# Small PSUM tiles in a bank of their own, single-bank maxima, and a last part with one batch a slot

## The chip, the cores and the metric

The kernel runs on one core of a Trainium2 chip. The metric is the device time of one execution in microseconds. TensorE (PE) multiplies matrices into PSUM, which has eight banks of 512 float32 per partition. VectorE (DVE), ScalarE (ACT) and GpSimd (POOL) work on the results, and SyncE (SP) issues most of the DMA transfers. Each engine runs its own list of instructions in order, and waits on semaphores where it needs another engine's work.

## The reference

Input `x` is 8 batches x 512 tokens x 128 features. Cut to what matters:

```python
xn = layernorm(x)                                  # no scale, no bias
# s: attention, 16 query heads of width 8 on 8 key/value heads, plus a memory part
q, k, v = xn @ Wq, xn @ Wk, xn @ Wv
probs = softmax(q4 @ k4.T / sqrt(8))               # per batch and head, 512 x 512
a_dot = probs @ v4
a_mem = (elu(q) @ memory) / (elu(q) @ memory_norm)
s = a_dot * (1 - w) + a_mem * w                    # w = sigmoid(memory_weight)
# g: mixture of experts, 8 experts, hidden width 512, the best 2 of each token
h = gelu(xn @ w1[e].T + b1[e])
y = sum over the 2 experts of gate * (h @ w2[e].T + b2[e])
out = x + s * silu(y)
```

## The kernel before

A front part loads `x`, normalises it, projects it, chooses the experts, and scatters each token's row into slots in DRAM (`x_slots`), twice, with 64 indirect DMAs on GpSimd (L564). After that comes one long loop, which this text calls the middle and the last part.

The loop runs over slots k from -11 to 257, and every engine has a function `slot(k)` with its own share of slot k. The engines are not held together slot by slot: only semaphores tie them. Attention is cut into 32 units (4 heads of one batch each), and a unit into 8 pairs (128 rows x 2 heads). The feed-forward part is cut into 20 blocks of 512 slots, one every 10 slots of the loop from slot 21.

- `scores(k)` on TensorE: two matmuls (L967) for the maxima of pair k + 11, and two (L974) for the exponentials of pair k. VectorE reduces the first two to row maxima, `neg_max` (L815), in one instruction over two banks; ScalarE turns the others into `probs` (L668). ScalarE's tiles are in a ring of three single banks, 4 to 6.
- `turn_maxima(u)`, at k = 8u - 3: the unit's maxima are transposed (L981). VectorE splits them into `m_hi` (L823) and `m_lo` (L825), and SP writes both into `q_stack` by DMA (`maxima_rows`, L467). The scores of slot 8u wait for these rows (`m_rows`).
- `turn_output(u)`, at k = 8u + 9: the unit's output is transposed (L988). VectorE divides it into `o_tmp` (L830, L834), and GpSimd adds it to `att` (L585). There is one `o_tmp`, so VectorE waits for the addition before (`att_ready`).
- `turn_rows(n)` at slot 21 + 10n (L996, copied by ScalarE at L681), `hidden(n, f)` one slot later (L1007, read by VectorE at L840, then Gelu on ScalarE), and `result(n, q)` (L1018, read by VectorE at L849) in slots 33 + 10n + 2q. The last block's four results are in slots 223 to 226.
- `sums` in even slots (L1030): `probs` times the values.
- `second_part(n)` on SP loads the second weights and `b2_rows` of block n.

TensorE's order in a slot is scores, turn_maxima, turn_output, turn_rows, the first hidden tile, sums, the other hidden tiles, result. VectorE's order is maxima, turned maxima, output, hidden, result, and in the last part silu and product.

VectorE's tiles all pass through one ring. `readers()` numbers them in the order in which VectorE reads them; `vector_bank` gives each a pair of banks, 0 and 1 or 2 and 3, in turn; `free_vector` lets TensorE write a tile once the reader two before it is done:

```python
def vector_bank(*item):
    return 2 * (VECTOR[item] % 2)
def free_vector(*item):
    if VECTOR[item] >= 2:
        pe.wait_ge(vector_free, VECTOR[item] - 1)
```

The last part: at slot 230 (`RELOAD`) SP waits until all results are stored and loads the two partial results of four batches (L487), and at slot 238 those of the other four. From slot 236 GpSimd adds them (L597), one batch every second slot. ScalarE takes the tanh (L686) at slots 240, 242 and so on, and VectorE does silu (L861) and the product with `att` (L870) one slot later. GpSimd adds `x` (L605) after its last slot for seven batches, VectorE for the eighth (L882), and SP stores the batches.

## Time and profile before

| | |
|---|---|
| runs, median (lowest to highest) | 683.78 us (683.52 to 685.32), 3 runs |
| profiled execution, its own time | 684.34 us |
| its span in the trace | 682.5 us |
| TensorE busy | 526.0 us (77%), granted clock 0.935 on average |
| VectorE busy | 496.3 us (73%) |
| ScalarE busy | 432.0 us (63%) |
| GpSimd busy | 220.2 us (32%) |
| maxima (L815) | 256 instructions, 1225 ns each |
| middle, 400 to 450 us | PE busy 43.06 us, DVE 37.48, ACT 35.21 |

The time of the profiled execution is a little more than its span; the rest lies around the span. Busy shares are averages over the front, the middle and the last part. A row of the timeline gives the start in us from the start of the span, the duration, the engine, the line, the operation with its output and input, how many instructions were merged, and in brackets how long the engine had been idle and what ended that. "PEclk" is TensorE's granted clock as a share of 2.4 GHz.

### The profile page before, as it was taken

How to read it: one execution, taken by the hardware profiler on the slowest of the kernel's cores; microseconds unless marked ns; L12 is line 12 of the kernel's file. 1: busy time of each engine (PE TensorE's matmuls, PEld its weight loads, DVE VectorE, ACT ScalarE, POOL GpSimd, SP SyncE). 2: the span in 40 equal slices, each digit the busy share in tenths (PEclk: the TensorE clock that was granted, in tenths of full speed). 3: DMA queues.
4: the chain of work that ended last, by engine and by line, in shares of the span. 5: the costliest groups of instructions: out<-in, count | busy, mean ns of one | idle time of the engine just before them, and what ended most of it. 6: DMA issues, size and time to landing. Idle time of an engine off the chain costs nothing.

```text
span 682.5 us, 10883 instructions
## 1 busy us (share of the span) xinstructions
PE 526.0 (77%) x3444; PEld 265.1 (39%) x3444; DVE 496.3 (73%) x828; ACT 432.0 (63%) x723; POOL 220.2 (32%) x270
## 2 busy tenths in 40 slices
PE   0848557587888888988888889888898888877671
PEld 0814222133444444444444444444444444433220
DVE  5586787677677777777777777777777677757965
ACT  2525406558477767776777677667767676766871
POOL 3417757700123312331233123302321331123544
PEclk9968957989899999999999999999999999979975
DMA  9707644232213423343332234232342433301703
GB/s 269 233 7 229 180 140 111 84 104 69 72 55 112 121 67 98 95 111 98 94 106 86 74 102 127 62 87 64 113 119 68 112 84 91 88 30 46 220 16 108
DMA packets 69798, 70.83 MB, mean 104 GB/s; under 512 B 15984, under 2 KB 49008, under 8 KB 69744
## 3 DMA queue, kind: packets, MB, share of 16 engines
q1 hardware_dynamic: 65136, 60.65, 32.2%
q0 software_dynamic: 4608, 9.51, 4.2%
q8 instruction: 28, 0.46, 0.3%
q14 instruction: 26, 0.21, 0.1%
HBM read 45.85 MB, written 23.74 MB: 102 GB/s over the span
## 4 chain that ended last, share of the span: by engine, by line
PE 50%; DVE 22%; POOL 9%; issue 7%; DMA 4%; SPq 4%; ACT 3%; POOLq 0%; DVEq 0%
PE ps L1030 15%; DVE neg_max L815 15%; PE ps L967 13%; PE ps L1007 10%; POOL x_slots L564 9%; PE ps L1018 9%; DMA b_rows<-in_b_experts 2%; DVE h_f L840 2%; PE ps L908 1%; ACT probs L668 1%; DVE att L870 1%; SPq L426 1%; DMA xs<-in_x 1%; DMA x_slots<-xn,slots 1%; DVE xnT L861 1%
## 5 line engine op out<-in xcount | busy, mean ns | idle before, releaser
L668 ACT ACTIVATE probs<-ps 128x512 f32<-128x512 f32 x512 | 277.8, 595 | 185.5 <-PE ps L974 185.1
L815 DVE TENSOR_REDUCE neg_max<-ps 128x2 f32<-128x1024 f32 x256 | 312.6, 1225 | 61.4 <-PE ps L967 52.4
L967 PE MATMUL ps<-k_rot,q_stack 32*128 32x512 f32 x512 | 133.9, 521 | 53.4 <-DVE neg_max L815 28.2
L1030 PE MATMUL ps<-probs,v_pair 128*32 128x512 f32 x1024 | 143.3, 633 | 1.2 <-ACT probs L668 1.2
L974 PE MATMUL ps<-q_stack,k_rot 32*128 32x512 f32 x512 | 133.2, 515 | 2.1 <-ACT probs L668 2.1
L1018 PE MATMUL ps<-scratch,h_f 128*128 128x128 f32 x640 | 94.3, 292 | 32.7 <-DVE neg_max L815 26.5
L967 PEld LDWEIGHTS ps<-k_rot,q_stack 32*128 32x128 f32 x512 | 50.9, 191 | 176.4 <-issue 96.6
L1018 PEld LDWEIGHTS ps<-scratch,h_f 128*128 128x128 f32 x640 | 79.6, 195 | 54.2 <-DVE neg_max L815 35.9
L585 POOL TENSOR_TENSOR att<-att,o_tmp 128x128 f32<-128x128 f32 x31 | 14.8, 477 | 243.9 <-DVE o_tmp L834 243.8
L576 POOL DMA_INDIRECT y_tokens<-y_rows,y_ids x80 | 78.1, 976 | 33.4 <-issue 18.3
L1007 PE MATMUL ps<-x_cols,scratch 128*128 128x256 f32 x320 | 83.2, 398 | 1.5 <-ACT x_cols L681 0.9
L840 DVE TENSOR_TENSOR h_f<-ps,bias 128x512 f32<-128x512 f32 x80 | 55.2, 690 | 37.9 <-PE ps L1007 36.0
L1007 PEld LDWEIGHTS ps<-x_cols,scratch 128*128 128x128 f32 x320 | 55.9, 189 | 35.2 <-DVE h_f L840 23.2
L564 POOL DMA_INDIRECT x_slots<-xn,slots x64 | 62.9, 983 | 19.6 <-issue 18.9
L974 PEld LDWEIGHTS ps<-q_stack,k_rot 32*128 32x128 f32 x512 | 49.0, 188 | 10.5 <-ACT probs L668 9.0
L849 DVE TENSOR_TENSOR y_rows<-ps,b_rows 128x128 f32<-128x128 f32 x80 | 23.0, 287 | 38.6 <-PE ps L1018 38.1
L570 POOL CAST y_ids<-x_rows 128x4 uint32<-128x4 f32 x20 | 3.7, 187 | 114.3 <-DVE y_rows L849 114.3
L660 ACT ACTIVATE h_f<-h_f 128x2048 f32<-128x2048 f32 x20 | 38.2, 1911 | 0.2
L1030 PEld LDWEIGHTS ps<-probs,v_pair 128*32 128x32 f32 x1024 | 20.6, 110 | 35.9 <-issue 28.1
L988 PE MATMUL ps<-consts,pv_sb 128*128 128x128 f32 x128 | 21.9, 296 | 9.0 <-ACT pv_sb L675 9.0
L661 ACT ACT_TABLE_LOAD x20 | 25.7, 1283 | 0.4
L660 ACT ACT_TABLE_LOAD x20 | 25.7, 1283 | 0.4
(101 smaller groups left out, 391.6 us busy)
## 6 DMA issues: line engine op xcount, KB each, us to landing
scratch<-in_w_experts SPq DMA_DIRECT2D x80, 256.0 KB, 2.5
x_slots<-pads SPq DMA_DIRECT2D x20, 260.0 KB, 5.4
x_rows<-x_slots SPq DMA_DIRECT2D x20, 260.0 KB, 3.0
q_stack<-q_rows SPq DMA_DIRECT2D x128, 36.0 KB
q_rows<-q_split SPq DMA_DIRECT2D x16, 256.0 KB
b_rows<-in_b_experts SPq DMA_DIRECT2D x40, 64.0 KB
xs<-in_x SPq DMA_DIRECT2D x8, 256.0 KB, 4.6
k_rows<-k_split SPq DMA_DIRECT2D x16, 128.0 KB
```

Source lines behind the costliest of these rows:

```text
L564: pool.indirect_dma_start(out=x_slots, out_offset=bass.IndirectOffsetOnAxis(ap=slots[:, k, t:t + 1], axis=0), in_=xn[:, t, :], in_offset=N ...
L576: pool.indirect_dma_start(out=y_tokens, out_offset=bass.IndirectOffsetOnAxis(ap=y_ids[:, n % 2, q:q + 1], axis=0), in_=y_rows[:, q, :], in ...
L660: A.activation(h, h, ACT.Gelu).then_inc(gelu_ready, 1)
L661: A.activation(warm[:, 0:1], eps[:], ACT.Exp)
L668: A.activation(probs[:, t % 8, :], ps[:, scalar_bank("exp", t), :], ACT.Exp, scale=SCALE)\
L815: V.tensor_reduce(neg_max[:, u % 2, 4 * j + c:4 * j + c + 5:4], ps[:, bank:bank + 2, :], AX.X, ALU.max, negate=True).then_inc(vector_free, 1)
L840: V.tensor_tensor(h_f32[:, n % 2, f, :].rearrange("p (h s) -> p h s", h=2), ps[:, vector_bank("hidden", n, f), :].rearrange("p (h s) -> p ...
L967: ins = T.matmul(ps[:, bank + j - j0, :], q_stack[r, u % 4, P * c:P * (c + 1)], k_rot[r, u // 2 % 3, :], start=True, stop=True)
L974: T.matmul(ps[:, scalar_bank("exp", 2 * k + j - j0), :], k_rot[r, u // 2 % 3, P * c:P * (c + 1)], q_stack[r, u % 4, :], start=True, stop=T ...
L1007: ins = T.matmul(ps[:, vector_bank("hidden", n, f), r], w1[:, n % 2, h, P * f:P * (f + 1)], x_cols[:, r], start=True, stop=True)
L1018: ins = T.matmul(ps[:, vector_bank("result", n, q), 0:DM], h_f32[:, n % 2, f, P * q:P * (q + 1)], w2[:, n % 2, q // 2, P * f:P * (f + 1)], ...
L1030: ins = T.matmul(ps[32 * j:32 * j + 32, 7, :], v_pair[:, u // 2 % 2, c, VW * j:VW * j + 32], probs[:, 4 * (c % 2) + j, :], start=(c == 0), ...
```

## The change

VectorE's tiles are divided. Turned maxima, outputs and results get a list of their own (`SMALL`), bank 3, and semaphores `small_full` and `small_free`; TensorE writes such a tile once every earlier one has been read. Maxima and hidden tiles go through a ring of three single banks, 0 to 2. A pair of maxima is now two tiles with two reductions, and TensorE writes both once the bank of the second is free. `o_tmp` has three buffers. `second_part(n)` may be issued up to three slots earlier, which the step of eight slots turns into eight for half of the blocks. In the last part `FINAL` is 238 instead of 240, one batch is taken in each slot instead of every second, the second half of the reload is at slot 234, and GpSimd's last additions (`last_sum`) stand in the slots.

```diff
-RELOAD, FINAL = 230, 240
+RELOAD, FINAL = 230, 238
@@ second_part_at
-        t = MOE_FIRST + MOE_STEP * n + 2
+        t = MOE_FIRST + MOE_STEP * n - 1
         if k == t + (6 - t) % 8:
@@ readers
         if has_pair(k + LEAD):
-            vector["maxima", k + LEAD] = len(vector)
+            for j in range(2):
+                vector["maxima", 2 * (k + LEAD) + j] = len(vector)
-            vector["turned maxima", u] = len(vector)
+            small["turned maxima", u] = len(small)
-            vector["output", u] = len(vector)
+            small["output", u] = len(small)
-            vector["result", *nq] = len(vector)
+            small["result", *nq] = len(small)
@@ vector_bank
-    return 2 * (VECTOR[item] % 2)
+    return VECTOR[item] % 3
@@
-        o_tmp = sb("o_tmp", [P, TPB, 4, DH])
+        o_tmp = sb("o_tmp", [P, 3, TPB, 4, DH])
@@ SyncE, slot
-                if k in (RELOAD, RELOAD + 8):
-                    for b in range(4 * (k > RELOAD), 4 + 4 * (k > RELOAD)):
+                if k in (RELOAD, RELOAD + 4):
+                    for b in range(k - RELOAD, k - RELOAD + 4):
@@ GpSimd
+            def last_sum(b):
+                r = slice(b * TPB, (b + 1) * TPB)
+                pool.wait_ge(f_prod, b + 1)
+                pool.tensor_tensor(att[:, r, :], att[:, r, :], xs[:, r, :], ALU.add).then_inc(fin_ready, 1)
+
             def slot(k):
+                b = k - 3 - FINAL
+                if 0 <= b < BATCH - 1:
+                    last_sum(b)
...
-                if FINAL <= k + 4 and (k - FINAL) % 2 == 0 and (k + 4 - FINAL) // 2 < BATCH:
-                    b = (k + 4 - FINAL) // 2
+                b = k + 2 - FINAL
+                if 0 <= b < BATCH:
@@ ScalarE, slot
-                if k >= FINAL and (k - FINAL) % 2 == 0 and (k - FINAL) // 2 < BATCH:
-                    b = (k - FINAL) // 2
+                b = k - FINAL
+                if 0 <= b < BATCH:
@@ VectorE, slot
-                    V.tensor_reduce(neg_max[:, u % 2, 4 * j + c:4 * j + c + 5:4], ps[:, bank:bank + 2, :], AX.X, ALU.max,
-                                    negate=True).then_inc(vector_free, 1)
+                    for j in (j0, j0 + 1):
+                        t = 2 * i + j - j0
+                        dve.wait_ge(vector_full, VECTOR["maxima", t] + 1)
+                        V.tensor_reduce(neg_max[:, u % 2, 4 * j + c:4 * j + c + 1], ps[:, vector_bank("maxima", t), :],
+                                        AX.X, ALU.max, negate=True).then_inc(vector_free, 1)
...
-                    if u >= 1:
-                        dve.wait_ge(att_ready, u)
-                    V.tensor_tensor(o_tmp[:], o[:, :, :, 0:DH], rden[:].unsqueeze(3).to_broadcast([P, TPB, 4, DH]),
-                                    ALU.mult).then_inc(vector_free, 1)
+                    if u >= 3:
+                        dve.wait_ge(att_ready, u - 2)
+                    V.tensor_tensor(o_tmp[:, u % 3], o[:, :, :, 0:DH], rden[:].unsqueeze(3).to_broadcast([P, TPB, 4, DH]),
+                                    ALU.mult).then_inc(small_free, 1)
...
-                if k >= FINAL and (k - FINAL) % 2 == 1 and (k - FINAL) // 2 < BATCH:
-                    b = (k - FINAL) // 2
+                b = k - 1 - FINAL
+                if 0 <= b < BATCH:
                     silu(b)
@@ TensorE
-                if VECTOR[item] >= 2:
-                    pe.wait_ge(vector_free, VECTOR[item] - 1)
+                if VECTOR[item] >= 3:
+                    pe.wait_ge(vector_free, VECTOR[item] - 2)
+
+            def free_small(*item):
+
+                if SMALL[item] >= 1:
+                    pe.wait_ge(small_free, SMALL[item])
@@ scores
-                    free_vector("maxima", i)
+                    free_vector("maxima", 2 * i + 1)
```

The waits and banks of turned maxima, outputs and results follow from this: `free_vector`, `vector_full` and `vector_free` become `free_small`, `small_full` and `small_free` wherever they stand for one of these.

## Rows read from the trace of the kernel before

**Rows 1.** Page, section 4: chain that ended last, shares of the span by engine.
```profile
PE 50%; DVE 22%; POOL 9%; issue 7%; DMA 4%; SPq 4%; ACT 3%; POOLq 0%; DVEq 0%
```

**Rows 2.** Timeline (columns as explained above), turned maxima beside a result.
```profile
251.53 1.23 DVE L815 TENSOR_REDUCE neg_max<-ps 128x2 f32<-128x1024 f32 x1 [0.20 <-PE ps L967]
...
252.68 0.27 DVE L823 CAST m_hi<-ps 16x128 fp32r<-16x128 f32 x1
...
252.81 1.16 PE L1018 MATMUL ps<-scratch,h_f 128*128 128x128 f32 x8 [1.06 <-DVE neg_max L815]
252.98 0.28 DVE L825 TENSOR_TENSOR m_lo<-ps,m_hi 16x128 fp32r<-16x128 f32 x1
...
253.90 0.50 PE L967 MATMUL ps<-k_rot,q_stack 32*128 32x512 f32 x2
```

**Rows 3.** Timeline, output beside a result.
```profile
245.22 1.16 PE L1018 MATMUL ps<-scratch,h_f 128*128 128x128 f32 x8 [0.39 <-DVE neg_max L815]
245.36 0.29 DVE L834 TENSOR_TENSOR o_tmp<-ps,rden 128x128 f32<-128x128 f32 x1
```

**Rows 4.** Timeline, a result alone in its slot.
```profile
248.18 1.16 PE L1018 MATMUL ps<-scratch,h_f 128*128 128x128 f32 x8
248.28 1.23 DVE L815 TENSOR_REDUCE neg_max<-ps 128x2 f32<-128x1024 f32 x1 [0.21 <-PE ps L967]
...
249.56 0.50 PE L967 MATMUL ps<-k_rot,q_stack 32*128 32x512 f32 x2 [0.23 <-DVE neg_max L815]
```

**Rows 5.** Timeline, VectorE's last hidden read and its next maxima.
```profile
240.06 0.69 DVE L840 TENSOR_TENSOR h_f<-ps,bias 128x512 f32<-128x512 f32 x1 [0.36 <-PE ps L1007]
...
240.67 1.22 DVE L815 TENSOR_REDUCE neg_max<-ps 128x2 f32<-128x1024 f32 x1
```

**Rows 6.** Timeline, two results that wait for the second part.
```profile
172.11 1.13 PE L1018 MATMUL ps<-scratch,h_f 128*128 128x128 f32 x8 [2.11 <-DMA b_rows<-in_b_experts]
...
173.61 1.82 PE L1030 MATMUL ps<-probs,v_pair 128*32 128x512 f32 x8
...
541.26 1.13 PE L1018 MATMUL ps<-scratch,h_f 128*128 128x128 f32 x8 [1.36 <-DMA b_rows<-in_b_experts]
...
542.75 1.07 PE L1030 MATMUL ps<-probs,v_pair 128*32 128x512 f32 x8
```

**Rows 7.** Timeline, end of the scatter and block 0's rows.
```profile
136.69 0.29 DVE L834 TENSOR_TENSOR o_tmp<-ps,rden 128x128 f32<-128x128 f32 x1 [5.05 <-POOL att L585]
...
137.49 0.40 SPq L448 DMA_DIRECT2D x_rows<-x_slots  x1
...
142.14 1.06 PE L996 MATMUL ps<-consts,x_rows 128*128 128x128 f32 x4
```

**Rows 8.** Page, section 6: DMA issues, KB each, median us to landing.
```profile
x_rows<-x_slots SPq DMA_DIRECT2D x20, 260.0 KB, 3.0
```

**Rows 9.** Timeline, the last part.
```profile
628.43 0.42 SPq L487 DMA_DIRECT2D xnT<-y_tokens  x1
...
637.65 0.53 SPq L467 DMA_DIRECT2D q_stack<-m_lo  x1
...
639.42 0.50 PE L967 MATMUL ps<-k_rot,q_stack 32*128 32x512 f32 x2 [0.87 <-DMA q_stack<-m_lo]
...
650.37 0.28 DVE L825 TENSOR_TENSOR m_lo<-ps,m_hi 16x128 fp32r<-16x128 f32 x1
...
659.13 0.68 DVE L861 SCALAR_TENSOR_TENSOR xnT<-xn,xnT 128x512 f32<-128x512 f32 x1
...
660.02 0.63 ACT L686 ACTIVATE xn<-xnT 128x512 f32<-128x512 f32 x1
...
663.87 1.76 DVE L861 SCALAR_TENSOR_TENSOR xnT<-xn,xnT 128x512 f32<-128x512 f32 x1
...
673.64 0.69 DVE L882 TENSOR_TENSOR att<-att,xs 128x512 f32<-128x512 f32 x1
```

**Rows 10.** Windows: stretch, length, busy us per engine, PEclk, DMA, GB/s.
```profile
642.00:644.00 2.00, 1.55 (x15) 0.45 (x13) 1.97 (x5) 1.77 (x5) 0.81 (x2) 1.00 1.07 309
```

More of the change, by code:

```diff
@@ L453, in second_part @@
                 if n >= 2:
-                    sp.wait_ge(vector_free, VECTOR["result", n - 2, 3] + 1)
+                    sp.wait_ge(small_free, SMALL["result", n - 2, 3] + 1)
                 for h in range(2):
@@ L463, in maxima_rows @@
             def maxima_rows(u):
-                sp.wait_ge(vector_free, VECTOR["turned maxima", u] + 1)
+                sp.wait_ge(small_free, SMALL["turned maxima", u] + 1)
                 for row, part in ((24, m_hi), (25, m_lo)):
@@ L600, in _ @@
                 slot(k)
-            for b in range(BATCH - 1):
-                r = slice(b * TPB, (b + 1) * TPB)
-                pool.wait_ge(f_prod, b + 1)
-                pool.tensor_tensor(att[:, r, :], att[:, r, :], xs[:, r, :], ALU.add).then_inc(fin_ready, 1)
         @block.scalar
@@ L673, in slot @@
                     if u >= 1:
-                        act.wait_ge(vector_full, VECTOR["output", u - 1] + 1)
+                        act.wait_ge(small_full, SMALL["output", u - 1] + 1)
                     A.copy(pv_sb[:], ps[:, 7, :]).then_inc(pv_copied, 1)
@@ L817, in slot @@
                 u = unit_at(k, -3)
                 if u is not None:
-                    bank = vector_bank("turned maxima", u)
-                    dve.wait_ge(vector_full, VECTOR["turned maxima", u] + 1)
+                    dve.wait_ge(small_full, SMALL["turned maxima", u] + 1)
                     if u >= 1:
                         dve.wait_ge(m_rows, 32 * u)
-                    V.tensor_copy(m_hi[:], ps[0:16, bank, 0:P]).then_inc(m_hi_ready, 1)
+                    V.tensor_copy(m_hi[:], ps[0:16, 3, 0:P]).then_inc(m_hi_ready, 1)
@@ L824, in slot @@
                     dve.wait_ge(m_hi_ready, u + 1)
-                    V.tensor_tensor(m_lo[:], ps[0:16, bank, 0:P], m_hi[:].bitcast(F32), ALU.subtract).then_inc(vector_free, 1)
+                    V.tensor_tensor(m_lo[:], ps[0:16, 3, 0:P], m_hi[:].bitcast(F32), ALU.subtract).then_inc(small_free, 1)
                 u = unit_at(k, 9)
                 if u is not None:
-                    dve.wait_ge(vector_full, VECTOR["output", u] + 1)
-                    o = ps[:, vector_bank("output", u), :].rearrange("p (t j d) -> p t j d", t=TPB, j=4)
+                    dve.wait_ge(small_full, SMALL["output", u] + 1)
@@ L874, in _ @@
             part = unit_columns(UNITS - 1)
-            dve.wait_ge(vector_free, VECTOR["output", UNITS - 1] + 1)
+            dve.wait_ge(small_free, SMALL["output", UNITS - 1] + 1)
             dve.wait_ge(att_ready, UNITS - 1)
-            V.tensor_tensor(part, part, o_tmp[:], ALU.add).then_inc(att_last, 1)
+            V.tensor_tensor(part, part, o_tmp[:, (UNITS - 1) % 3], ALU.add).then_inc(att_last, 1)
             dve.wait_ge(att_last, 1)
@@ L963, in scores @@
                     u, c, j0 = pair_at(i)
-                    bank = vector_bank("maxima", i)
                     for j in (j0, j0 + 1):
                         r = slice(32 * j, 32 * j + 32)
-                        ins = T.matmul(ps[:, bank + j - j0, :], q_stack[r, u % 4, P * c:P * (c + 1)],
-                                       k_rot[r, u // 2 % 3, :], start=True, stop=True)
-                    ins.then_inc(vector_full, 1)
+                        T.matmul(ps[:, vector_bank("maxima", 2 * i + j - j0), :], q_stack[r, u % 4, P * c:P * (c + 1)],
+                                 k_rot[r, u // 2 % 3, :], start=True, stop=True).then_inc(vector_full, 1)
                 if has_pair(k):
```

42 lines of the change are left out of this document (21 added, 21 removed).

## The prediction

> **What bounds the kernel now.** First the chain that ended last [rows 1]: TensorE matmuls and VectorE's maxima (L815) follow each other through the whole middle; GpSimd is in it only where it scatters rows, before block 0. No engine is full: TensorE is busy 526.0 of 682.5 us, VectorE 496.3. What sets the pace is how the two hand PSUM banks to each other inside a slot, so I read the timeline of single slots and compare start times on TensorE. Three kinds of slot matter, all odd ones, since even slots are filled by the sums (L1030).
>
> The first kind has a feed-forward result (L1018) beside the turned maxima. VectorE starts the maxima at 251.53, and TensorE, whose result needs the bank pair, starts it at 252.81, as soon as the maxima are reduced. VectorE reads the turned maxima meanwhile, until 252.98 + 0.28 [rows 2]. The second kind has a result beside the turned output; again the result waits only for the maxima, 0.39 us, while o_tmp is written at 245.36, later than the result's start [rows 3]. In the third kind, with the result alone, the result starts at once, and it is the next slot's scores that wait for the maxima: 0.23 us [rows 4].
>
> Slots with a hidden part (L1007) end when ScalarE has finished its Gelu and first exponential. The change alters nothing there, so I leave them as they are.
>
> **1. Maxima in single banks, small tiles in a bank of their own (the middle).** A half of the maxima is a 128x512 read. Its price: L840, of the same width, starts at 240.06 and the next VectorE instruction at 240.67, so 0.61 a half, 1.22 a pair [rows 5], where the 128x1024 form gives way after 1.15 (251.53 to 252.68, rows 2). I take +0.07 a pair. The bounds are 0 and +0.19: each instruction lasts 0.69 recorded, and a 0.04 hand-over may not overlap.
>
> Result alone: TensorE no longer waits for the pair. The next scores wait for its first half, VectorE's start + 0.69 + 0.04 = 248.28 + 0.73 = 249.01, and TensorE is done with the result only at 248.18 + 1.09 = 249.27 (the 1.09 is 252.81 to 253.90 in rows 2). Against 249.56 that is -0.29 [rows 2, 4].
>
> Result beside turned maxima: here the single small bank is a new wait. TensorE issues the turned maxima and then the result into the same bank, so the result waits until VectorE, in its fixed order, has done both halves and both reads. It starts at 252.98 + 0.28 + 0.04 + 0.07 = 253.37 instead of 252.81: +0.56. Behind it on TensorE stand the next slot's scores and sums, and nothing fills the time. Result beside output: 245.36 + 0.29 + 0.04 + 0.07 = 245.76 instead of 245.22: +0.54 [rows 2, 3].
>
> How many of each: turned maxima and outputs fall on slots k = 5 and 1 modulo 8, so on every k that is 1 modulo 4. Results fall on 33 + 10n + 2q for n up to 18, and on slots 223 to 226. Of these 80, two of four per block collide, plus slot 225: 39. The others in odd slots are 38 + slot 223 = 39; slots 224 and 226 are even, hold the sums as well and are full. Sum: 39 x 0.55 - 39 x 0.29 = 21.5 - 11.3 = +10.2 us. The first result after a hidden slot, where it stands alone (9 times), also loses a wait for the last hidden read, some 0.11 more each, -1.0: +9.2 us. With the bounds of the half's price: 6.5 to 14.
>
> Outputs and turned maxima in slots without results gain little: the scores after them no longer wait for a whole pair (up to 0.4), but every eighth slot waits for the transfer of the maxima rows, which starts 0.07 later, and that takes most of it back.
>
> **2. Second part of the weights asked for earlier.** For n = 0, 1, 4, 5 and so on the request moves 8 slots ahead, and no wait on SP's queue comes later for it: the result it waits for lies in an earlier slot. In the trace two results stand for it, 2.11 and 1.36 us [rows 6]. Both lie beside an output, where 0.39 of VectorE's wait [rows 3] is paid anyway: -2.7. After the first, TensorE runs at its lower level: eight sums take 1.82 instead of 1.07, so with the scores and the result beside them some 1.2 us more. Together -3.9, bounds -2.7 and -4.5.
>
> **3. Three o_tmp buffers.** They end one stall: at slot 17 VectorE waits 5.05 us for GpSimd, which is still scattering rows [rows 7]. What is late next is block 0's rows: SP can ask for x_rows only after the last scatter, at 137.49, and they take 3.0 [rows 8], so turn_rows can't start before 140.5, against 142.14. That is -1.6, and a few tenths for a clock that did not fall (L996 took 1.06 there). The maxima ahead of slot 0 become slower, since TensorE now waits for half of the pair just written, but that goes into the same 3 us of slack. I take -2.3, bounds 0 and -3.5.
>
> **4. The last part, one batch a slot.** Three steps.
> (a) SP now issues all 16 reloads of 256 KB in a row, since group two moves from slot 238 to 234, ahead of slot 237's rows of maxima. Before, those rows were issued between the groups, the last at 637.65, and slot 240's scores started at 639.42 [rows 9]. 4.19 MB at 309 GB/s [rows 10] last 13.6 us; from 628.43, with a start-up and m_lo's own 1.7 behind them, slot 240 starts near 644.5: +5. Bounds: 0, if the small transfer overtakes, and +7.
> (b) VectorE then has, in slots 240 to 244, five pairs (6.1), an output (0.6), five silus and five products, before it reads the turned maxima of slot 245. Alone such an elementwise step is 0.68 recorded, 0.61 in sequence; with GpSimd adding at the same time it took 1.76 [rows 9]. GpSimd has last_sum and the sum of y in each of these slots, some 2.4 us of work; the first runs beside the maxima, the second beside the silu. So about four of the ten are slow: 4 x 1.5 + 6 x 0.61 = 9.7. From 644.5: 0.85 + 6.1 + 0.6 + 9.7 + 0.6 gives m_lo at 662.3, against 650.37 + 0.28: +11.7. Bounds: all ten fast, and no delay in (a), +3; all slow, +17.
> (c) After that the end gains. From 650.65 to the last addition at 673.64 + 0.69 it takes 23.7 us; in the new order five tanhs of 0.63 are gone from ScalarE there [rows 9], of which I take a third as on the path (1.0), the last product and additions have no GpSimd beside them (its sums are done by then), -1.4, and VectorE no longer holds up the last output and slot 246, -1.5: -4 in all, bounds -2.5 and -6.
> The tail: +11.7 - 4 = +7.7, bounds -3 and +13.
>
> The Trainium skill ("SBUF — State Buffer", section "Who interferes with whom") calls the port pair shared by VectorE and GpSimd an exclusive lock: whoever comes second "fully blocks". By that the slow step would cost a GpSimd addition and its own 0.68 in sum, about what the trace shows, and would make (b) no cheaper where more of them meet. The same skill ("DMA: Bandwidth & Descriptors", section "Queues, rings and completion order") says that descriptors of one ring are consumed in ring order; by that the rows of maxima can't overtake the reloads and (a) would be at its +5, not 0. No row before shows a small transfer issued behind such a load.
>
> **The sum.** +9.2 - 3.9 - 2.3 + 7.7 = +10.7 us on the profiled execution's 684.34 (span 682.5), so 695.0. That execution is 0.56 above the median of the runs, 683.78, so I predict 694.4. A measurement of this kernel tells about 0.3% (2 us) from no change.
>
> **Rivals.**
> A. The tail works nearly as meant: the rows of maxima come through, and most elementwise steps are fast. Then step 4 is near 0, and the time 683.78 + 9.2 - 3.9 - 2.3 = 686.8. For it: GpSimd is idle most of the time before slot 240. Against: VectorE has no idle time in slots 239 to 244 to take 9.7 us. Chance 0.18.
> B. On the other side, faster: the tail's end gains more than its start loses. That needs (c) at -6 and (a) and (b) hidden together: 686.8 - 5.4 = 681.4. It decides the sign once the tail is better than -5. For it: the last 20 us of before are serial. Chance 0.14, more than half of it below 681.7.
> C. The small bank costs nothing, because TensorE's waits in those slots end with something else. Only the -11.3 and the rest remain: about 673. Against it: the order of VectorE's queue is fixed, and the reads end after the maxima. Chance 0.05.
> D. TensorE's clock falls in the slots with turned maxima: idle 1.6 us there instead of 1.1. A wait of 1.36 us left the clock at 2.4 GHz; after one of 2.11 it went to 1.2 GHz and eight sums took 1.82 [rows 6]. 20 times 1.3 us: about 720. Chance 0.05.
> The forecast itself, 688 to 703, has 0.58.
>
> The range, 683 to 704, leaves out C, D and half of B. Faster by over 0.3%: 0.13 (C and part of B). Within 0.3%: 0.12 (from A and B). Slower: 0.75.
>
> **What would show it.** Step 1: L1018 beside the turned maxima waits for VectorE's m_lo, 1.6 us, and scores in slots with a result alone start 1.52 after the last ones. VectorE's busy time grows by about 256 x 0.15 = 40 us with little effect. Step 2: no wait for b_rows. Step 3: no wait for GpSimd at o_tmp, and L996 first starts near 140.5. Step 4: all reloads in one row on SP, PE idle ahead of slot 240 for a DMA of m_lo, L861 and L870 near 1.7 us in slots 241 to 243, and after the last exponential a shorter end. Blocks in the middle as long as before, or shorter, would make step 1 wrong; slot 240 on time would make (a) wrong.

## The result, and the profile after

| | before | changed |
|---|---|---|
| runs, median (lowest to highest) | 684.55 us (683.52 to 688.07), 4 runs | 717.09 us (715.20 to 720.43), 4 runs |
| profiled execution, its span | 682.5 us | 715.8 us |
| granted clock of TensorE, mean | 0.935 | 0.888 |
| TensorE, VectorE busy | 526.0, 496.3 us | 547.0, 508.8 us |

The kernel before has one run more here than in the table of its profile, 688.07 us. The changed kernel takes 1.0471 times as long, 95% interval 1.0415 to 1.0527. The forecast of 694.4 us had the direction right, but the time lies 13 us above the range of 683 to 704.

The page of the changed kernel: the chain that ended last, which answers to [rows 1], and three groups (busy us, mean ns of one; idle time before, and what ended most of it).

```profile
PE 50%; ACT 17%; DVE 16%; issue 9%; SPq 3%; DMA 3%; POOL 1%; DVEq 0%; ACTq 0%; POOLq 0%
...
L821 DVE TENSOR_REDUCE neg_max<-ps 128x1 f32<-128x512 f32 x512 | 329.6, 686 | 65.1 <-PE ps L976 50.2
...
L1038 PE MATMUL ps<-probs,v_pair 128*32 128x512 f32 x1024 | 158.2, 694 | 1.2 <-ACT probs L673 1.2
...
L1026 PE MATMUL ps<-scratch,h_f 128*128 128x128 f32 x640 | 99.2, 301 | 50.2 <-DVE m_lo L830 31.5
```

L1026 is the result. It now stands idle for 50.2 us in all, most of it behind m_lo, as the forecast said it would. The sums (L1038) are what it did not foresee: the instructions are the same, yet each takes 694 ns, against 633 before. The windows below show why. VectorE's busy time grew by 12.5 us, where the forecast expected about 40: each half is recorded at 686 ns, but the next starts 0.61 us after it, so a good part of the recorded time overlaps, and the maxima as a group went only from 312.6 to 329.6 us.

To see where the 33.3 us of span come from, I compare the start of each slot's scores on TensorE in both timelines:

| stretch | before | changed | difference | forecast |
|---|---|---|---|---|
| start of the trace to slot 33 | 168.47 | 168.14 | -0.3 | -2.3 |
| slot 33 to 227 | 451.45 | 475.83 | +24.4 | +5.3 |
| slot 227 to 240 | 19.50 | 25.59 | +6.1 | +5 |
| slot 240 to the end of the span | 43.08 | 46.24 | +3.2 | +2.7 |

The last part cost 9.3 us, near the 7.7 that were forecast. Most of the error lies in the middle. So first the slot with a result beside turned maxima, which answers to [rows 2], from the timeline of the changed kernel.

```profile
253.82 0.49 PE L976 MATMUL ps<-k_rot,q_stack 32*128 32x512 f32 x2
...
254.33 1.29 DVE L821 TENSOR_REDUCE neg_max<-ps 128x1 f32<-128x512 f32 x2 [0.16 <-PE ps L976]
...
255.53 0.27 DVE L828 CAST m_hi<-ps 16x128 fp32r<-16x128 f32 x1
255.84 0.28 DVE L830 TENSOR_TENSOR m_lo<-ps,m_hi 16x128 fp32r<-16x128 f32 x1
256.17 1.16 PE L1026 MATMUL ps<-scratch,h_f 128*128 128x128 f32 x8 [1.63 <-DVE m_lo L830]
257.26 0.50 PE L976 MATMUL ps<-k_rot,q_stack 32*128 32x512 f32 x2
```

From scores to scores it is 3.44 us. The median of the 19 such slots is 3.46, against 2.91 before: the forecast +0.55. A result alone, which answers to [rows 4], goes from 250.81 to 252.34:

```profile
250.81 0.49 PE L976 MATMUL ps<-k_rot,q_stack 32*128 32x512 f32 x2
...
251.25 1.16 PE L1026 MATMUL ps<-scratch,h_f 128*128 128x128 f32 x8
...
252.34 0.50 PE L976 MATMUL ps<-k_rot,q_stack 32*128 32x512 f32 x2
```

That is 1.53 against 1.82 before: the forecast -0.29. The order of the work behaves as worked out, then. Now another slot with turned maxima, slot 37, in the timeline:

```profile
176.22 0.49 PE L976 MATMUL ps<-k_rot,q_stack 32*128 32x512 f32 x2
...
178.56 1.16 PE L1026 MATMUL ps<-scratch,h_f 128*128 128x128 f32 x8 [1.63 <-DVE m_lo L830]
179.65 0.79 PE L976 MATMUL ps<-k_rot,q_stack 32*128 32x512 f32 x2
...
180.38 1.94 PE L1038 MATMUL ps<-probs,v_pair 128*32 128x512 f32 x8
```

and the windows of the same stretch (columns as in [rows 10]; PEclk is the third number from the end):

```profile
176.00:178.00 2.00, 0.81 (x9) 0.31 (x5) 1.68 (x4) 1.35 (x3) 0.00 (x0) 1.00 0.04 12
178.00:180.00 2.00, 1.44 (x12) 1.26 (x12) 0.71 (x4) 0.00 (x0) 0.00 (x0) 0.92 0.02 4
180.00:182.00 2.00, 2.00 (x12) 0.20 (x8) 1.34 (x3) 1.08 (x2) 0.00 (x0) 0.50 0.51 137
182.00:184.00 2.00, 2.00 (x16) 1.31 (x12) 0.93 (x2) 0.86 (x2) 0.00 (x0) 0.72 0.00 0
```

The idle time of 1.63 us is the same as at 256.17, but here TensorE goes from 2.4 to 1.2 GHz behind it (a "fall" from here on). The eight sums take 1.94 us instead of 1.06, and slots 38 and 39 together are 1.5 us longer than usual. From slot 33 up to slot 222 (another fall, at the end of slot 222, is in every kernel of the study) there are 13 such falls, 11 behind turned maxima and 2 behind an output, with 20.2 us of slots longer than their kind. That is the missing time: 24.4 - 20.2 = 4.2, against the forecast's 5.3.

The two falls behind an output are in slots 113 and 193, each right after a slot with a hidden part. There no single idle time is long. In the timeline, slot 113:

```profile
362.08 0.66 PE L996 MATMUL ps<-consts,pv_sb 128*128 128x128 f32 x4 [0.36 <-ACT pv_sb L680]
...
363.64 1.72 PE L1026 MATMUL ps<-scratch,h_f 128*128 128x128 f32 x8 [0.90 <-DVE o_tmp L839]
```

The eight matmuls of the result take 1.72 us instead of 1.16, so the clock falls during them, behind idle times of 0.36 and 0.90 us (and one of 0.35 before the scores).

The last part in the timeline of the changed kernel, which answers to [rows 9]:

```profile
652.49 0.42 SPq L489 DMA_DIRECT2D xnT<-y_tokens  x1
...
664.41 0.84 SPq L489 DMA_DIRECT2D xn<-y_tokens  x1
665.30 0.53 SPq L469 DMA_DIRECT2D q_stack<-m_hi  x1
665.87 0.53 SPq L469 DMA_DIRECT2D q_stack<-m_lo  x1
669.56 0.79 PE L976 MATMUL ps<-k_rot,q_stack 32*128 32x512 f32 x2 [7.49 <-DMA q_stack<-m_lo]
...
677.22 1.26 POOL L586 TENSOR_TENSOR att<-att,xs 128x512 f32<-128x512 f32 x1
677.34 1.69 DVE L866 SCALAR_TENSOR_TENSOR xnT<-xn,xnT 128x512 f32<-128x512 f32 x1
...
678.44 1.63 POOL L608 TENSOR_TENSOR xnT<-xnT,xn 128x512 f32<-128x512 f32 x1
678.96 1.67 DVE L875 TENSOR_TENSOR att<-att,xnT 128x512 f32<-128x512 f32 x1
...
686.83 0.28 DVE L830 TENSOR_TENSOR m_lo<-ps,m_hi 16x128 fp32r<-16x128 f32 x1
...
712.39 0.69 DVE L887 TENSOR_TENSOR att<-att,xs 128x512 f32<-128x512 f32 x1
```

SP issues all 16 reloads first, and slot 240 waits 7.49 us for m_lo. Silu and product take 1.69 and 1.67 where GpSimd adds. From slot 240 to the end TensorE stays at 1.2 GHz in the changed kernel, where in the kernel before it came back. One window of the changed kernel, and then one of the kernel before:

```profile
700.00:704.00 4.00, 3.31 (x20) 0.77 (x12) 0.00 (x0) 2.10 (x5) 0.00 (x0) 0.50 0.00 0
```

```profile
660.00:664.00 4.00, 2.63 (x20) 0.80 (x16) 3.98 (x4) 3.91 (x9) 4.00 (x4) 1.00 0.00 0
```

### The profile page after: what moved, and what is told of

The parts are those of the page before. It is cut to its first block, busy times and chain, and to the rows that moved or that the text cites. A ratio compares the mean times of both kernels' runs of the same rounds, so it can differ in the third digit from the quotient of the medians.

```text
span 715.8 us, 11136 instructions
## 1 busy us (share of the span) xinstructions
PE 547.0 (76%) x3444; PEld 275.2 (38%) x3444; DVE 508.8 (71%) x1084; ACT 432.5 (60%) x723; POOL 218.1 (30%) x270
## 4 chain that ended last, share of the span: by engine, by line
PE 50%; ACT 17%; DVE 16%; issue 9%; SPq 3%; DMA 3%; POOL 1%; DVEq 0%; ACTq 0%; POOLq 0%
PE ps L1038 15%; PE ps L976 15%; PE ps L1026 13%; DVE neg_max L821 8%; ACT h_f L665 4%; ACT L666 4%; ACT L665 4%; ACT probs L673 3%; DMA k_rows<-k_split 2%; SPq L489 2%; PE ps L982 1%; PE ps L913 1%; ACT x_cols L686 1%; PE ps L1004 1%; PE ps L996 1%
## 5 line engine op out<-in xcount | busy, mean ns | idle before, releaser
L821 DVE TENSOR_REDUCE neg_max<-ps 128x1 f32<-128x512 f32 x512 | 329.6, 686 | 65.1 <-PE ps L976 50.2
L976 PE MATMUL ps<-k_rot,q_stack 32*128 32x512 f32 x512 | 140.4, 541 | 58.7 <-DVE neg_max L821 35.5
L1038 PE MATMUL ps<-probs,v_pair 128*32 128x512 f32 x1024 | 158.2, 694 | 1.2 <-ACT probs L673 1.2
L982 PE MATMUL ps<-q_stack,k_rot 32*128 32x512 f32 x512 | 140.7, 546 | 2.1 <-ACT probs L673 2.1
L1026 PE MATMUL ps<-scratch,h_f 128*128 128x128 f32 x640 | 99.2, 301 | 50.2 <-DVE m_lo L830 31.5
L976 PEld LDWEIGHTS ps<-k_rot,q_stack 32*128 32x128 f32 x512 | 53.7, 198 | 191.4 <-DVE neg_max L821 128.6
L1026 PEld LDWEIGHTS ps<-scratch,h_f 128*128 128x128 f32 x640 | 83.4, 203 | 71.7 <-issue 28.4
L1015 PE MATMUL ps<-x_cols,scratch 128*128 128x256 f32 x320 | 79.6, 392 | 1.1 <-ACT x_cols L686 1.1
L1015 PEld LDWEIGHTS ps<-x_cols,scratch 128*128 128x128 f32 x320 | 57.5, 189 | 29.2 <-DVE h_f L845 16.8
L982 PEld LDWEIGHTS ps<-q_stack,k_rot 32*128 32x128 f32 x512 | 51.6, 198 | 14.2 <-ACT probs L673 12.7
L1038 PEld LDWEIGHTS ps<-probs,v_pair 128*32 128x32 f32 x1024 | 21.5, 115 | 39.1 <-issue 23.9
L996 PE MATMUL ps<-consts,pv_sb 128*128 128x128 f32 x128 | 22.5, 301 | 8.7 <-ACT pv_sb L680 8.7
```

The lines of the kernel that those rows point to most:

```text
L821: V.tensor_reduce(neg_max[:, u % 2, 4 * j + c:4 * j + c + 1], ps[:, vector_bank("maxima", t), :], AX.X, ALU.max, negate=True).then_inc(vec ...
L976: T.matmul(ps[:, vector_bank("maxima", 2 * i + j - j0), :], q_stack[r, u % 4, P * c:P * (c + 1)], k_rot[r, u // 2 % 3, :], start=True, sto ...
L982: T.matmul(ps[:, scalar_bank("exp", 2 * k + j - j0), :], k_rot[r, u // 2 % 3, P * c:P * (c + 1)], q_stack[r, u % 4, :], start=True, stop=T ...
L1015: ins = T.matmul(ps[:, vector_bank("hidden", n, f), r], w1[:, n % 2, h, P * f:P * (f + 1)], x_cols[:, r], start=True, stop=True)
L1026: ins = T.matmul(ps[:, 3, 0:DM], h_f32[:, n % 2, f, P * q:P * (q + 1)], w2[:, n % 2, q // 2, P * f:P * (f + 1)], start=(f == 0), stop=(f = ...
L1038: ins = T.matmul(ps[32 * j:32 * j + 32, 7, :], v_pair[:, u // 2 % 2, c, VW * j:VW * j + 32], probs[:, 4 * (c % 2) + j, :], start=(c == 0), ...
```

## The experiments

The theory: the collisions of the small bank cost what was worked out, and the idle time that they make lets TensorE's clock fall in part of these slots. The rival is a cost of the new order itself, or of the last part. The kernels ran in three groups, each on one chip: e1 to e4 (the kernel before took 685.0 us beside them), e5 to e8 (682.1), and e9 to e12 (683.9). Each run is one execution, except e8 and e12 with four. Seven executions of the kernel before on the second chip lay between 680.7 and 689.0 us, and four of the changed kernel between 715.2 and 720.4, so a few us between two totals of one execution each show nothing; the stretches of the trace show more. "Middle" is slot 33 to slot 227; the kernel before has 451.45 us there, the changed one 475.83.

**e1: results back in VectorE's ring; the small bank keeps turned maxima and outputs.**

```diff
-            small["result", *nq] = len(small)
+            vector["result", *nq] = len(vector)
...
-                free_small("result", n, q)
+                free_vector("result", n, q)
```

> The changed kernel, with one part undone: results go back into VectorE's ring (now the ring of three single banks); turned maxima and outputs keep bank 3. Theory A: the loss in the middle comes from results that queue behind turned maxima and outputs in the one small bank, and TensorE's clock falls because of that longer idle. Then a result starts right after the turned tile; the scores after it wait for the second half of the maxima, 0.54 + 1.30 + 0.04 = 1.88 us after the last scores, so slots with a result beside a turned tile fall from 3.46 to about 1.9 us (39 of them), slots with a result alone rise from 1.53 to 1.88 (39), the 13 falls of the clock (1.5 us each) go: 717 - 62 + 14 - 20 = 649 us. Theory B: the clock falls because the maxima are read in halves from single banks, whatever the results do. Then the falls stay: about 669 us or more.

657.3 us, between the two forecasts and nearer to theory A. The middle is 413.79 us, with not one fall ahead of slot 222, and the slots with turned maxima and a result last 1.85 us. So it is the result's place in the single small bank that costs the time, not single banks or halves of maxima. It takes away 62 us of the middle, and the falls are only 20 of them. The rest is the collision itself: slots of 3.46 us instead of 1.85 (turned maxima) or 2.27 (output), some 54 us for 19 of the first and 20 of the second, less 0.35 in each slot with a result alone (1.88 instead of 1.53), some 14. Theory A had 1.9 for both kinds; that the output's slots last 2.27 is its 8 us. In a ring of three the colliding result waits neither for the pair of maxima nor for the small reads; the kernel before has the first of these two waits.

**e2: four transposes without use ahead of the result beside turned maxima.** They write a bank that the next exponential overwrites.

```diff
+                if nq is not None and has_pair(k):
+                    t = 2 * k + 2
+                    pe.wait_ge(scalar_free, SCALAR["exp", t] - 2)
+                    for q in range(TPB):
+                        T.transpose(ps[:, scalar_bank("exp", t), P * q:P * (q + 1)], ident, ident)
```

> The changed kernel, with four transposes of the identity added on TensorE (0.66 us, into a free bank of ScalarE's ring, never read) right after the turned maxima, in slots that also have a result, where TensorE otherwise idles about 1.6 us. Theory A: the slots keep their 3.46 us, since the result still waits for VectorE, but the idle is cut in two and the clock stays up after them; of the 13 falls, the 11 at turned maxima go, 1.5 us each: 717 - 17 = 700 us, in spite of 0.7 us more matmul work 20 times. Theory B (the falls have nothing to do with that idle): 717 us, as before, or more.

698.3 us, for 717. The slots still last 3.46 us, since VectorE's order is unchanged, but there are 2 falls in place of 13, and the middle takes 458.72. Of the 19 us by which the kernel is faster, 17.1 lie in the middle; 2.9 lie ahead of slot 33, where the edit changes nothing. More work on TensorE makes the middle shorter. This is the run that tells the theory from its rival: 2 falls, where the executions with the same order of work and no filled slots have 11 to 23. One of the two is in slot 133, where the idle time is 1.29 us even so, the other in slot 153, beside an output, which has no filler.

**e3: the changed kernel with the last part of before.** The edit undoes `FINAL`, the one batch a slot, the reload's second half and `last_sum`.

> The changed kernel with the whole last part of before: reload at slots 230 and 238, one batch every second slot from 240, GpSimd's last additions after the loop. Theory A: the new last part costs what the traces show, 6.6 us at slot 240 and some 6 us in slots 241 to 245, 2.3 us after the last m_lo, less 5.5 us that the very end lost around TensorE's sequencer: about 9 us come back, 708 us. Rival: the new last part is late only because the middle left TensorE's clock low, and costs nothing by itself: 717 us.

707.6 us. The middle is the same, 475.62 with its 13 falls in the same slots; slot 227 to 240 takes 19.31 again. The last part is therefore worth about 10 us, near the forecast.

**e4: the kernel before, with each pair of maxima reduced by two instructions.**

```diff
-                    V.tensor_reduce(neg_max[:, u % 2, 4 * j + c:4 * j + c + 5:4], ps[:, bank:bank + 2, :], AX.X, ALU.max,
-                                    negate=True).then_inc(vector_free, 1)
+                    V.tensor_reduce(neg_max[:, u % 2, 4 * j + c:4 * j + c + 1], ps[:, bank, :], AX.X, ALU.max, negate=True)
+                    V.tensor_reduce(neg_max[:, u % 2, 4 * j + c + 4:4 * j + c + 5], ps[:, bank + 1, :], AX.X, ALU.max,
+                                    negate=True).then_inc(vector_free, 1)
```

> The kernel before, with one edit: the two banks of a pair of maxima are reduced by two instructions instead of one; banks, ring and waits stay. It measures the halves by themselves. Theory A: the second half ends 0.07 us later than the single reduction did; about 100 waits of TensorE in the middle and 20 elsewhere end with a pair: +8 us at most, 692 us, and no new falls of the clock. Theory B (halves are what disturbs the clock or cost their full 0.19 us a pair): 704 us or more.

693.8 us. The timeline of e4, turned maxima beside a result:

```profile
255.41 0.69 DVE L815 TENSOR_REDUCE neg_max<-ps 128x1 f32<-128x512 f32 x1
256.02 0.68 DVE L816 TENSOR_REDUCE neg_max<-ps 128x1 f32<-128x512 f32 x1
...
256.76 1.16 PE L1019 MATMUL ps<-scratch,h_f 128*128 128x128 f32 x8 [1.07 <-DVE neg_max L816]
```

The halves start 0.61 apart, and each of the three kinds of slot with a result is 0.07 longer: the term of the sum. 78 x 0.07 = 5.5 us of the 7.1 that the middle grows; the waits for b_rows grew too, from 4.0 to 5.7 us, with a fall behind two of them. The total is 1.8 above the forecast, which also expected no new fall: there is one in slot 133, where no b_rows wait stands and the idle time before the result is 0.99 us. The price of a half was right.

**e5 and e10: the changed kernel with the second half of the reload at slot 238.**

```diff
-                if k in (RELOAD, RELOAD + 4):
-                    for b in range(k - RELOAD, k - RELOAD + 4):
+                if k in (RELOAD, RELOAD + 8):
+                    for b in range(4 * (k > RELOAD), 4 + 4 * (k > RELOAD)):
```

> The changed kernel with the second half of the reload back at slot 238, behind slot 237's rows of maxima on SP's queue; everything else of the new last part stays. Theory A: the 7.5 us in which TensorE waited ahead of slot 240 come only from SP's 16 loads in a row; slot 240 comes 6.6 us earlier. The tanhs of batches 4 to 7 then meet later data, but slots 241 to 244 are bound by VectorE anyway, so of the 6.6 us about 5 reach the end: 712 us. Rival: the loads only change place with the wait (batches 4 to 7 arrive when ScalarE wants them and it blocks its exponentials): 717 us.

731.7 us in e5, slower than the changed kernel instead of 5 us faster: a miss. But slot 227 to 240 took 19.32 us as forecast; the middle had grown, to 495.55, with 23 places of falls. Whether the moved reload did that or the chip could not be told from e5 alone, so the same kernel ran again as e10, beside e9, **the changed kernel unaltered**.

> The changed kernel once more, as a yardstick for the two kernels run beside it on the same chip. Theory (its middle is set by how often TensorE's clock falls, which differs between executions): another number of falls than the 13 of its first profile is possible, and slot 33 to slot 227 lasts 450 to 455 us plus about 1.6 us a fall; time 705 to 735. Rival (the middle's length is set by the order of work alone): 475.8 us for slots 33 to 227 as before, time within 2 us of 717.

> The changed kernel with the second half of the reload at slot 238, a second time, now beside the changed kernel itself. Theory (the reload ahead of slot 237's rows of maxima costs 6.3 us at slot 240, and the 731.67 of the first time came from more falls of the clock in the middle): slots 227 to 240 in 19 to 20 us, 6 us less than in the changed kernel; the middle as long as that of the changed kernel on this chip plus or minus 1.6 us times the difference in falls. Rival (moving the reload lengthens the middle): slots 33 to 227 longer again than in the changed kernel with as many falls.

| | time | middle | places of falls | slot 227 to 240 | slot 240 to end |
|---|---|---|---|---|---|
| changed, profile after | 717.6 | 475.83 | 13 | 25.59 | 46.24 |
| e9, the same | 722.2 | 472.90 | 11 | 25.41 | 46.26 |
| e5, reload later | 731.7 | 495.55 | 23 | 19.32 | 44.78 |
| e10, the same | 724.0 | 488.08 | 19 | 19.31 | 44.83 |

The timeline of e10 shows why slot 240 is on time: the rows of maxima pass between the two groups.

```profile
670.76 1.09 SPq L489 DMA_DIRECT2D xn<-y_tokens  x1
675.03 0.53 SPq L469 DMA_DIRECT2D q_stack<-m_hi  x1
675.61 0.53 SPq L469 DMA_DIRECT2D q_stack<-m_lo  x1
676.18 0.45 SPq L489 DMA_DIRECT2D xnT<-y_tokens  x1
...
677.37 0.50 PE L976 MATMUL ps<-k_rot,q_stack 32*128 32x512 f32 x2 [1.20 <-ACT probs L673]
```

The reload's 6 us are shown twice. The middle differs between executions of one kernel, by 2.9 and 7.5 us, and follows the number of falls. e9's rival is out: its middle is 472.90, not 475.8, with two falls fewer. Of the slots from 33 to 221, take away what each is longer than the median of its kind in the changed kernel, and 454.5 to 455.7 us of the middle remain in all four. So the order of work costs the same each time, and the falls are the rest. By its theory e10's middle was to be 472.9 + 8 x 1.6 = 485.7 us, and it measured 488.1. e10 has 8 places more than e9 on the same chip, though nothing in the edit comes before slot 234. Two executions of each can't tell whether that is chance; I leave it open.

e9 came out 4.6 us slower than the first profile for another reason, its start. A window of e9, and then the same one of e2:

```profile
116.00:120.00 4.00, 3.47 (x17) 0.82 (x16) 2.87 (x6) 2.16 (x4) 3.09 (x4) 0.50 0.32 84
```

```profile
116.00:120.00 4.00, 2.11 (x24) 0.62 (x23) 3.06 (x7) 2.17 (x4) 3.08 (x4) 1.00 0.27 80
```

All kernels enter the loop at 1.2 GHz. The clock rises near 112 us before and in e2, near 125 in the changed kernel, and near 150 in e9, where slot 33 starts at 175.83 (before 168.47, changed 168.14, e2 165.27). In the window above TensorE is busy 3.47 of 4.00 us in e9 and stays at 1.2 GHz even so. Why the rise comes when it does is open.

**e6: the kernel before with the earlier second part and three o_tmp.** The edit is those two parts of the change and no more.

> The kernel before with two parts of the change alone: second_part up to three slots earlier, and three o_tmp buffers. Theory A: both waits for b_rows in the middle go (2.8 us and 1.2 us of low clock), and block 0 starts 1.6 to 2 us earlier, since here the slots ahead of 0 keep their pace: 685 - 4 - 2 = 679 us. Rival: the start gains nothing, because slot 21 waits for the scattered rows whatever happens: 681 us; or SP's earlier request pushes another transfer late: 685 us.

676.8 us, beside 682.1, and below all seven executions of the kernel before on this chip. The middle takes 444.87, 6.6 us less than before, and no wait for b_rows is left. In the timeline of e6 the start of block 0:

```profile
138.09 0.40 SPq L448 DMA_DIRECT2D x_rows<-x_slots  x1
...
140.89 0.66 PE L996 MATMUL ps<-consts,x_rows 128*128 128x128 f32 x4 [2.06 <-DMA x_rows<-x_slots]
```

The wait for GpSimd at o_tmp is gone, and x_rows is what is late next, as forecast: L996 starts 1.25 earlier than in [rows 7]. But slot 33 starts at 168.01, only 0.5 sooner. SP asked for x_rows 0.6 later here than before (138.09, not 137.49), so counted from there the gain at L996 is 1.85 us and at slot 33 1.1. Behind the wait of 2.06 us TensorE falls to 1.2 GHz, from 141.4 to 144.9.

**e7: the second tile of a pair waits for its own bank.**

```diff
-                    free_vector("maxima", 2 * i + 1)
+                    free_vector("maxima", 2 * i)
...
                     for j in (j0, j0 + 1):
                         r = slice(32 * j, 32 * j + 32)
+                        if j > j0:
+                            free_vector("maxima", 2 * i + 1)
```

> The changed kernel, with TensorE's wait for the ring taken tile by tile: the first of two maxima is written when its own bank is free, the second when its own is. Theory A: the slots ahead of 0 run at VectorE's pace, 1.22 us instead of 1.57, so slot 0 comes 3 to 4 us earlier; block 0 then finds TensorE at slot 21 before its rows and starts 1.5 to 3 us earlier; the middle stays as it is (a slot with a result beside a turned tile 3.46 us): 715 us. Rival: both matmuls end together whenever they start, so nothing changes ahead of slot 0: 717 us.

723.1 us. The lead ahead of slot 0 is faster: slot 0 starts at 103.86, against 106.61 in e5 on the same chip. Slot 33 starts at 167.04, against 170.25 in e5. The total does not show it, since the middle has 17 falls, against 13 in the first profile, and lasts 482.66 us, 6.8 more. A miss in the total.

**e8: e1 with the last part of before.** Four executions.

> Results in the ring of three (as in e1) and the last part of before (as in e3). If the two effects are independent, 657.3 - 10 = 647 us, 0.945 of the kernel before. If the last part was late only because of what came ahead of it, 657 us.

645.58 us (643.69 to 649.45), ratio 0.9461, interval 0.9389 to 0.9533: it beats both kernels, and is near the 647 of two independent effects. The middle is 413.96, again without a fall ahead of slot 222. Its timeline, turned maxima beside a result:

```profile
258.45 1.29 DVE L818 TENSOR_REDUCE neg_max<-ps 128x1 f32<-128x512 f32 x2
258.47 1.06 PE L1023 MATMUL ps<-scratch,h_f 128*128 128x128 f32 x8
...
259.66 0.27 DVE L825 CAST m_hi<-ps 16x128 fp32r<-16x128 f32 x1
259.80 0.50 PE L973 MATMUL ps<-k_rot,q_stack 32*128 32x512 f32 x2 [0.27 <-DVE neg_max L818]
```

The result starts together with the reduction of the maxima, and what is left is a wait of 0.27 us before the next scores.

**e11: filled slots, also where the result is beside an output, and the last part of before.** The five lines of e2, moved ahead of `result(*nq)` under `k % 4 == 1`.

> The changed kernel with the last part of before, and four transposes without use ahead of each result that shares its slot with turned maxima or an output, so that TensorE is not idle there. Theory (collision costs 0.55 us a slot by VectorE's fixed order, all the rest of the middle's growth is the clock): no falls, slots with a result beside turned maxima or an output stay at 3.46 us, slot 33 to slot 227 in 454 to 457 us, time 684 to 689. Rival (the longer middle is a growth of its own that sets in with the wait, whatever the clock does): slots 33 to 227 stay near 475, time 707.

690.05 us, a microsecond above what was expected, for one fall is left. The middle is 457.31. Slot 37 in the timeline of e11, to be held beside 178.56 above:

```profile
177.40 0.60 PE L1064 MATMUL ps<-consts 128*128 128x128 f32 x4
...
178.86 0.28 DVE L827 TENSOR_TENSOR m_lo<-ps,m_hi 16x128 fp32r<-16x128 f32 x1
179.19 1.16 PE L1023 MATMUL ps<-scratch,h_f 128*128 128x128 f32 x8 [1.19 <-DVE m_lo L827]
...
180.72 1.06 PE L1035 MATMUL ps<-probs,v_pair 128*32 128x512 f32 x8
```

The result waits for the same m_lo as long after its scores (2.35 against 2.34 us), TensorE idles 1.19 of it, and the sums keep 1.06. The middle without its one fall is 457.3 - 1.6 = 455.7. That is the changed order without the clock: 4.3 us above before (forecast +5.3), and 10.8 above e6, which has the same second part and o_tmp (forecast +9.2).

**e12: e8 with e7's wait.** Four executions.

> Results in VectorE's ring of three, the last part of before, and the second tile of a pair of maxima waits for its own bank only, instead of both for the second's. Theory (in a ring of three TensorE's wait for VectorE is nearly gone in the middle already, and what the finer wait gives lies in the lead ahead of slot 0, 2 us, behind which the scatter's rows have slack): 643 to 646, ratio 0.943 to 0.947. Rival (the pair's second tile still sets TensorE's pace in the slots with a result alone or in the lead): 640 or less.

642.72 us (640.39 to 646.50), ratio 0.9423, interval 0.9358 to 0.9488, the fastest kernel of the study. Its middle is 413.44, 0.5 shorter than in e8; slot 33 starts at 162.44 (e8: 165.83), so nearly all that the finer wait gives lies ahead of slot 33, as the theory said, though it is 3.4 us and not 2. By the totals it can't be told from e8 by the two intervals, which the theory said too; the time is 0.3 below its bound. The page of e12, the result's group:

```profile
L1025 PE MATMUL ps<-scratch,h_f 128*128 128x128 f32 x640 | 89.6, 283 | 0.1
```

The result's idle time, 50.2 us in the changed kernel, is 0.1, and its mean is 283 ns against 301.

## Why the prediction was wrong

The span grew by 33.3 us where the sum had 10.7. Of the 22.6 us between them 19.1 lie in the middle, 2.0 in the start and 1.6 in the last part. That the kernel came out slower was not luck: without the 20.2 us of the 13 falls it would take about 697, inside the range and slower as well.

**Step 1, the middle: the sum was right, and a term was missing.** The single terms hold: +0.07 a pair (e4), +0.55 in a colliding slot, -0.29 in one with the result alone, and +9.2 in all against 10.8 by e11 and e6. The step that failed is the sentence that priced the collision as idle time alone ("+0.56. Behind it on TensorE stand the next slot's scores and sums, and nothing fills the time"). Behind the longer idle time the same work may run at half the clock: 13 falls, 20.2 us. The sum put this at nothing. The mechanism was named, as rival D, with the right kind of slot for 11 of the 13 and a price of 1.3 us that measured 1.5 (1.8 in e5 and e10). D expected 20 falls where there were 13, so that its 720 came near 717 by two errors that partly cancel. I gave it 0.05 because of one row, the wait of 1.36 us without a fall [rows 6], although the new idle time of 1.6 lay between that and the 2.11 with a fall. Between two rows that differ, neither outcome was near certain. A chance of half, and a range that reached 720, would have been what the rows bore.

**Step 2, the second part: right in kind.** No wait for b_rows is left. e6 gives -6.6 for the middle, against -3.9, bounds -2.7 and -4.5. The kernel before has two falls in slots 33 to 221, in slot 34 behind the first wait and in slot 174; e6 has none. Slots 33 to 35 of before alone were 3.1 us longer than their kind, and a third wait for b_rows, 0.48 us at 447.59, was not in the forecast. This error and the 1.6 of step 1 have opposite signs, which is why the middle without its falls (4.2) lies as near to 5.3 as it does.

**Step 3, the start: -0.3 instead of -2.3.** The wait at o_tmp is gone, but "that goes into the same 3 us of slack" failed: slot 0 starts 4.4 us later (105.51 for 101.15), since a pair at the start of the lead takes 1.57 us instead of 1.13, and the clock rises some 13 us later. SP asks for x_rows at 139.19 instead of 137.49, and L1004, the L996 of before, starts at 142.48, where the forecast had 140.5. In e2 and e8 the clock rose at 112 and 120 us and did not fall again ahead of slot 33, as it did before (136 to 143); there slot 33 was 3.2 and 2.6 us ahead of before.

**Step 4, the last part: +9.3 instead of +7.7.** Counted from slot 227, each by the timelines:
- (a) +6.1, forecast +5, and shown by e3, e5 and e10. From the first load to slot 240 it took 17.1 us, where the forecast had 16.1. The 16 issues last from 652.49 to 665.25, many of them 0.84 us and more instead of 0.5. VectorE is done with m_lo at 660.92, but SP comes to m_hi at 665.30: counted from slot 227, m_lo is issued 4.2 us later than before. From its issue to the scores it takes 3.7 us instead of the 1.8 in [rows 9], the other 1.9. The reloads move 290 GB/s until 668 us and 78 from 668 to 670; the rows of maxima are there at 669.56. So the small transfer did not overtake, and that agrees with the rule of the Trainium skill ("DMA: Bandwidth & Descriptors", section "Queues, rings and completion order") that a ring is consumed in order.
- (b) +6.3: from slot 240's scores to the end of the last m_lo 17.55 us (669.56 to 687.11) instead of 11.23. The forecast had 11.7 - 5 = 6.7. Of the ten silus and products ahead of that m_lo three took 1.67 to 1.69 us and the others 0.68 to 0.95, where the forecast had four slow ones. TensorE's low clock is not the cause: in e5 and e10, where slot 240 starts at 2.4 GHz, this stretch takes 17.7 and 17.8 us. The steps that meet a GpSimd addition take up to 1.76 us, those alone 0.68. The silu at 677.34 begins while GpSimd adds, and ends 0.6 after that addition; the product at 678.96 ends 0.6 after GpSimd's next one. The Trainium skill's exclusive lock ("SBUF — State Buffer", section "Who interferes with whom") fits this: first the wait for the other, then one's own 0.6 to 0.7.
- (c) +2.3 instead of -4, from the last m_lo to the end of the last addition: 25.97 us instead of 23.68. TensorE stayed at 1.2 GHz through it, but that does not come from the new order alone: e3, e4, e11 and e12, with the old last part, stayed there too, and took 26.1 to 26.7. So at the same clock the new order gains only 0.2 us up to the last addition (0.4 by e10 and e6, at a mean granted clock of 0.57 each), and the three gains of which (c) was made up did not show there.
- Not in the sum at all: what follows the last addition, 8.17 us before and 2.72 in the changed kernel, -5.4. With it the end gained 3.1 us, near the 4 that (c) expected, for another reason. SP's waits show the difference, first those of the kernel before, then of the changed one:

```profile
SPq L218 <- PEq L218: 5.7, 1, 5.7
```

```profile
SPq L219 <- PEq L219: 0.2, 1, 0.2
```

  In the seven kernels with the old last part this closing wait for TensorE's sequencer was 2.8, 4.3 or 5.7 us; with the new one it was 0.2 in all seven executions. The wait is longer where TensorE's mean granted clock behind the last m_lo was higher: 2.8 us at 0.50, 4.3 at 0.57 and 5.7 at 0.72. What the old last part gained by the clock it lost here: from the last m_lo to the end of the span the seven took 31.4 to 32.0 us. No run was made to find out why.

**The other rivals.** A (the reload is harmless) falls with (a). B (the end gains more than its start loses) falls with the table: the part loses 9.3. C (the small bank costs nothing) falls with e1 and e11. The range left D out.

## What to carry to other kernels

Tiles that share one bank are written one after the other, each once the reader has read the one before. If that reader works in a fixed order and a long instruction stands ahead of that read, the writer waits for the long instruction too. So before small tiles are put into one bank, look at what the reader does ahead of each. Here the result belonged in the ring of three, where it hardly waits (0.1 us in all in e12), and that alone turns the 717 us into 657. Where a change makes TensorE idle longer in a slot that repeats, read from the trace what the clock did after idle times on both sides of the new one, and if the rows differ, give the clock a large chance and its full price. And before a transfer is moved on a queue, list the small transfers that will stand behind it.

## What the runs showed of the hardware that was not expected

- After the same idle time, 1.63 us at 178.56 and at 256.17, TensorE fell to 1.2 GHz once and stayed at 2.4 GHz once. Of the 38 colliding slots ahead of slot 222 it fell behind 13, 11, 19 and 23 in the four executions of the two kernels in the table, and in all four behind slots 45, 85, 125, 165 and 205, which are 40 slots apart, the period of the schedule. In e11, where the idle time at turned maxima is cut to 1.19 us (1.29 in slot 93), it fell behind one of 38, slot 93. What decides between two equal idle times is open.
- A fall does not need one long idle time: in slot 113 it came behind three of 0.35, 0.36 and 0.90 us.
- Work without use on TensorE made the middle 17 us shorter (e2), with 2 falls instead of 13.
- The time at which the clock first rises in the loop moved between 112 and 150 us from one kernel and execution to the next. Between two executions of the changed kernel (125 and 150) it goes with 7.7 us at slot 33.
- The issue of a 256 KB load on SP grew from 0.5 to between 0.74 and 1.28 us once some six of them were under way (from 655.82 on). 0.84 us for 256 KB is 312 GB/s, about what the queue moved then (289 to 311 GB/s from 658 to 668), as if SP could issue only as fast as the data went; no run tests that.
